# Products with the values of two chunks in one burst, image keys kept in DRAM, and another deal of the projections

### What is the reference?

```python
q = split_heads(x @ w_q)                       # x: (32, 256, 640)
k, v = split_heads(text @ w_k), split_heads(text @ w_v)   # text: (32, 248, 1024)
out_text = merge_heads(softmax(q @ k.T / sqrt(32)) @ v)
k_ip, v_ip = split_heads(ip_h @ w_k_ip), split_heads(ip_h @ w_v_ip)   # ip_h: (32, 8, 1024)
out_ip = merge_heads(softmax(q @ k_ip.T / sqrt(32) + mask_ip(bbox)) @ v_ip)
out = (out_text + out_ip) @ w_out + b_out + x
```

### Which lines change?

Products with the values are done for chunk 0 alone, then for chunks 1 and 2 together, then for 3 and 4 together, into the two halves of the `pv` bank. `probsT` has two slots. To make room, the image keys of all batches are written to DRAM in batch 0 and loaded back batch by batch into two slots. The projections are dealt out anew, but for batch 0, which keeps its first steps. The wait for a free stack moves from VectorE to SyncE. The bias moves to another place, and the setup writes the image keys by batch.

```diff
 
     WORK = [
-        ([("q", 0, 0, 5)], [("k", 0, 0, 5)]),
-        ([("k", 0, 5, 8), ("v", 0, 0, 2)], [("v", 0, 2, 6)]),
-        ([("v", 0, 6, 8), ("q", 1, 0, 3)], [("q", 1, 3, 5), ("k", 1, 0, 3)]),
+        ([("q", 0, 0, 5)], [("k", 0, 0, 8)]),
+        ([("q", 1, 0, 5)], [("v", 0, 0, 4)]),
+        ([("v", 0, 4, 8)], [("k", 1, 0, 3)]),
         ([("k", 1, 3, 8)], [("v", 1, 0, 4)]),
-        ([("v", 1, 4, 8)], [("q", 2, 0, 5)]),
-        ([("k", 2, 0, 5)], [("k", 2, 5, 8), ("v", 2, 0, 2)]),
-        ([("v", 2, 2, 6)], [("v", 2, 6, 8), ("q", 3, 0, 3)]),
+        ([("v", 1, 4, 8)], [("q", 2, 0, 5), ("k", 2, 0, 3)]),
+        ([("k", 2, 3, 8)], [("v", 2, 0, 4)]),
+        ([("v", 2, 4, 8)], [("q", 3, 0, 3)]),
         ([("q", 3, 3, 5), ("k", 3, 0, 4)], [("k", 3, 4, 8), ("v", 3, 0, 1)]),
         ([("v", 3, 1, 5)], [("v", 3, 5, 8), ("q", 4, 0, 2)]),
         ([("q", 4, 2, 5), ("k", 4, 0, 3)], [("k", 4, 3, 8)]),
     ]
     BLOCKS = {"q": DB, "k": CB, "v": CB}
-    ORDER = [(kind, n) for halves in WORK for half in halves for kind, n, at, _ in half if at == 0]
+    WORK_FIRST = [
+        ([("q", 0, 0, 5)], [("k", 0, 0, 5)]),
+        ([("k", 0, 5, 8), ("v", 0, 0, 2)], [("v", 0, 2, 6)]),
+        ([("v", 0, 6, 8), ("q", 1, 0, 3)], [("q", 1, 3, 5), ("k", 1, 0, 3)]),
+    ] + WORK[3:]
+
+    def order_of(work):
+        return [(kind, n) for halves in work for half in halves for kind, n, at, _ in half if at == 0]
+
+    def ends_of(work):
+        return [[[(kind, n) for kind, n, _, end in half if end == BLOCKS[kind]] for half in halves] for halves in work]
+
+    ORDER, ORDER_FIRST = order_of(WORK), order_of(WORK_FIRST)
     ITEMS = len(ORDER)
     HI_ITEMS = sum(kind != "v" for kind, _ in ORDER)
 
 
-    ENDS = [[[(kind, n) for kind, n, _, end in half if end == BLOCKS[kind]] for half in halves] for halves in WORK]
+    ENDS, ENDS_FIRST = ends_of(WORK), ends_of(WORK_FIRST)
...
+    def probs_slot(g):
+
+        return g % 2
...
+    BURSTS = {0: (0,), 1: (), 2: (1, 2), 3: (), 4: (3, 4)}
...
+    k_ip_dram = nc.dram_tensor("k_ip_dram", (P, B, CHUNKS, 2, IP), F32, kind="Internal").ap()
...
-        kip = sb("kip", [P, CHUNKS, 2, B * IP], F32R)
-        qk = sb("qk", [P, QK_SLOTS, 4, S], F32R)
+        kip = sb("kip", [P, 2, CHUNKS, 2, IP], F32R)
...
-        probsT = sb("probsT", [P, QB, HC, S])
+        AT = (QK_SLOTS - 1) * 4 * S
+        with nc.sbuf_tensor("ip_keys", [P, AT + B * CHUNKS * 2 * IP], F32R) as room:
+            ip_keys = room[:, AT:AT + B * CHUNKS * 2 * IP].rearrange("p (b c j i) -> p b c j i", c=CHUNKS, j=2, i=IP)
+        qk = sb("qk", [P, QK_SLOTS, 4, S], F32R)
+        probsT = sb("probsT", [P, 2, QB, HC, S])
...
+                def load_k_ip(b, odd):
+
+                    sp.dma_start(kip[:, odd, :, :, :].bitcast(F32), k_ip_dram[:, b, :, :, :]).then_inc(
+                        k_ip_loaded[odd], 16)
+
...
-                        if got:
-                            cb, _, c = got
-                            sp.wait_ge(pv_out, chunk_number(cb, c) + 1)
+                        for c in BURSTS[got[2]] if got else ():
+                            cb = got[0]
+                            sp.wait_ge(pv_out, chunk_number(cb, got[2]) + 1)
                             sp.dma_start(attn_dram[cb, :, c, :], attnT[:, c % 2, :]).then_inc(attn_saved[c % 2], 16)
                         if first(b) and s == 2:
                             sp.wait_ge(w_split, ROWS_DVE)
                             sp.wait_ge(w_split_late, len(ROWS_POOL))
-                            sp.dma_start(probsT[ROWS:P, 0, :, :], key_rows).then_inc(key_rows_loaded, 16)
+                            sp.dma_start(probsT[ROWS:P, 1, 0, :, :], key_rows).then_inc(key_rows_loaded, 16)
+                            sp.wait_ge(acc_free, CHUNKS)
+                            sp.dma_start(k_ip_dram, ip_keys.bitcast(F32)).then_inc(k_ip_saved, 16)
...
+                        if s == 7 and cur and not last(b):
+                            if first(b):
+                                sp.wait_ge(k_ip_saved, 16)
+                            else:
+                                sp.wait_ge(kip_copied, CHUNKS * b)
+                            load_k_ip(b + 1, (b + 1) % 2)
...
+                            if started(QB * (chunk_number(b, c) - STACKS + 1)):
+                                sp.wait_ge(scoresT_done, QB * (chunk_number(b, c) - STACKS + 1))
...
+                    if first(b) and item == ("q", QK_SLOTS - 1):
+                        act.wait_ge(k_ip_saved, 16)
...
                 def attention(chunk):
 
-                    if not chunk:
+                    if not chunk or not BURSTS[chunk[2]]:
                         return
-                    cb, _, c = chunk
-                    act.wait_ge(pv_done, chunk_number(cb, c) + 1)
-                    if started(saved_count(cb, c) - 16):
-                        act.wait_ge(attn_saved[c % 2], saved_count(cb, c) - 16)
-                    nc.scalar.activation(attnT[:, c % 2, :], pv[:, 0:S], ACT.Copy).then_inc(pv_out, 1)
+                    cb, _, end = chunk
+                    act.wait_ge(pv_done, chunk_number(cb, end) + 1)
+                    for c in BURSTS[end]:
+                        if started(saved_count(cb, c) - 16):
+                            act.wait_ge(attn_saved[c % 2], saved_count(cb, c) - 16)
+                    n = len(BURSTS[end])
+                    nc.scalar.activation(attnT[:, 0:n, :], pv[:, 0:n * S].rearrange("p (c q) -> p c q", c=n), ACT.Copy) \
+                        .then_inc(pv_out, n)
...
-                    if t == 0 and started(g):
-                        act.wait_ge(pv_done, g)
-                    nc.scalar.activation(probsT[:, t, :, :], scoresT[:, :, :], ACT.Exp).then_inc(probsT_done, 1)
+                    if t == 0 and started(g - 1):
+                        act.wait_ge(pv_done, g - 1)
+                    nc.scalar.activation(probsT[:, probs_slot(g), t, :, :], scoresT[:, :, :], ACT.Exp).then_inc(probsT_done, 1)
...
-                        if started(QB * (chunk_number(b, c) - STACKS + 1)):
-
-                            dve.wait_ge(scoresT_done, QB * (chunk_number(b, c) - STACKS + 1))
+                        if c == 0 and first(b):
+                            dve.wait_ge(k_ip_first, 1)
+                        elif c == 0:
+                            dve.wait_ge(k_ip_loaded[b % 2], 16 * ((b + 1) // 2))
                         nc.vector.tensor_copy(qk[:, stack_slot(turn, c), 2:4, TEXT:S],
-                                              kip[:, c, :, bass.ds(b * IP, IP)].bitcast(F32)).then_inc(kip_copied, 1)
+                                              kip[:, b % 2, c, :, :].bitcast(F32)).then_inc(kip_copied, 1)
...
                 def values(chunk):
 
-                    if not chunk:
+                    if not chunk or not BURSTS[chunk[2]]:
                         return
-                    cb, _, c = chunk
-                    g = chunk_number(cb, c)
-                    pe.wait_ge(probsT_done, QB * (g + 1))
-                    if c in (0, CHUNKS // 2):
-                        pe.wait_ge(acc_free, freed(cb, ("v", 1 if c == 0 else 3)))
-                    if c == 0:
+                    cb, _, end = chunk
+                    burst = BURSTS[end]
+                    pe.wait_ge(probsT_done, QB * (chunk_number(cb, end) + 1))
+                    if burst[0] == 0:
+                        pe.wait_ge(acc_free, freed(cb, ("v", 1)))
                         pe.wait_ge(v_ip_loaded, 16 * (cb + 1))
-                    if started(g):
-                        pe.wait_ge(pv_out, g)
-                    for t in range(QB):
-                        for h in range(HC):
-                            col = (HC * c + h) * DH
-                            mm = nc.tensor.matmul(pv[DH * h:DH * (h + 1), 0:S], v[:, t, col:col + DH],
-                                                  probsT[:, t, h, :], start=(t == 0), stop=(t == QB - 1))
-                    mm.then_inc(pv_done, 1)
+                    if CHUNKS // 2 in burst:
+                        pe.wait_ge(acc_free, freed(cb, ("v", 3)))
+                    if started(chunk_number(cb, burst[0])):
+                        pe.wait_ge(pv_out, chunk_number(cb, burst[0]))
+                    for c in burst:
+                        for t in range(QB):
+                            for h in range(HC):
+                                col = (HC * c + h) * DH
+                                mm = nc.tensor.matmul(pv[DH * h:DH * (h + 1), c % 2 * S:(c % 2 + 1) * S],
+                                                      v[:, t, col:col + DH],
+                                                      probsT[:, probs_slot(chunk_number(cb, c)), t, h, :],
+                                                      start=(t == 0), stop=(t == QB - 1))
+                    mm.then_inc(pv_done, len(burst))
...
-                        before, after = WORK[s] if cur else ((), ())
```

(70 more changed lines are left out.)

### What did one profiled run look like?

The page is one execution under the profiler, slowest core; times in us unless marked ns, Lnnn a source line. Parts: engine busy times, 40 slices in busy tenths (PEclk is TensorE's granted clock), DMA queues, the critical chain, the costliest instruction groups (busy, mean ns, idle before and its releaser), DMA issues.

```text
span 2020.8 us, 45650 instructions
## 1 busy us (share of the span) xinstructions
PE 1994.3 (99%) x16568; PEld 1868.5 (92%) x16568; DVE 1185.6 (59%) x3265; ACT 1210.9 (60%) x4093; POOL 669.5 (33%) x1447
## 2 busy tenths in 40 slices
PE   8999999999999999999999999999999999899999
PEld 7899999999999999999999999999999998799999
DVE  7666666666665665666666656666666666533333
ACT  7566666666666666666666666666666666411111
POOL 0333333333333333333333333333333333233322
PEclk9999999999999999999999999999999999999999
DMA  8777777777777777777777777777777777576665
GB/s 314 140 112 119 122 121 121 127 126 122 121 122 123 127 124 121 123 120 126 127 124 122 122 119 126 124 120 122 120 113 111 120 122 145 154 235 225 234 218 184
DMA packets 165423, 283.83 MB, mean 140 GB/s; under 512 B 14016, under 2 KB 117696, under 8 KB 161120
## 3 DMA queue, kind: packets, MB, share of 16 engines
q1 hardware_dynamic: 164928, 280.88, 72.5%
q10 hardware_dynamic: 288, 0.26, 0.0%
HBM read 112.66 MB, written 42.60 MB: 77 GB/s over the span
## 4 chain that ended last, share of the span: by engine, by line
PE 89%; DMA 5%; DVE 2%; ACT 2%; issue 1%; SPq 1%; POOL 0%; ACTq 0%; DVEq 0%; POOLq 0%
PE acc L896 67%; PE pv L984 7%; PE scores L999 7%; PE scoresT L1014 7%; DMA stacked<-qk 4%; ACT scores L638 1%; DMA x_in<-in_x_dram 1%; PE acc L925 0%; SPq L412 0%; DVE neg_max L804 0%; PE scoresT L940 0%; DMA spare<-in_L_xattn_w_k_ip_dram 0%; DVE wv_lo L731 0%; DVE stacked L857 0%; PE pv L925 0%
## 5 line engine op out<-in xcount | busy, mean ns | idle before, releaser
L638 ACT ACTIVATE scores<-scores,neg_max 128x248 f32<-128x248 f32 x1280 | 564.9, 442 | 302.5 <-DVE neg_max L804 299.8
L684 ACT ACTIVATE probsT<-scoresT 128x1024 f32<-128x1024 f32 x320 | 332.2, 1038 | 196.8 <-PE scoresT L1014 196.7
L518 POOL TENSOR_TENSOR shift<-neg_max,logs 128x8 f32<-128x8 f32 x320 | 65.0, 203 | 1059.3 <-ACT logs L651 936.1
L804 DVE TENSOR_REDUCE neg_max<-scores 128x4 f32<-128x992 f32 x320 | 377.7, 1180 | 0.0
L896 PE MATMUL acc<-cT_hi,wk_lo 128*128 128x248 f32 (+1 forms) x1304 | 360.4, 276 | 0.0
L896 PE MATMUL acc<-cT_hi,wk_hi 128*128 128x248 f32 x1280 | 357.0, 279 | 0.0
L896 PE MATMUL acc<-cT_lo,wk_hi 128*128 128x248 f32 x1280 | 353.1, 276 | 0.0
L896 PE MATMUL acc<-wv_hi,cT_hi 128*128 128x320 f32 x1024 | 324.3, 317 | 0.5 <-DVE wv_lo L731 0.4
L896 PE MATMUL acc<-wv_hi,cT_lo 128*128 128x320 f32 x1024 | 316.8, 309 | 0.0
L896 PE MATMUL acc<-wv_lo,cT_hi 128*128 128x320 f32 x1024 | 316.6, 309 | 0.0
L638 ACT ACTIVATION_READ_ACCUMULATOR scores<-scores,neg_max 128x1 f32 x1280 | 264.3, 207 | 0.0
(11 more groups left out here) (128 smaller groups left out, 4110.1 us busy)
## 6 DMA issues: line engine op xcount, KB each, us to landing
stacked<-qk SPq DMA_DIRECT2D x480, 256.0 KB, 6.1
ctx_in<-in_ctx_cols_dram SPq DMA_DIRECT2D x32, 1024.0 KB, 6.7
x_in<-in_x_cols_dram SPq DMA_DIRECT2D x32, 640.0 KB, 9.3
attn_dram<-attnT SPq DMA_DIRECT2D x160, 128.0 KB, 4.5
late<-attn_dram SPq DMA_DIRECT2D x30, 640.0 KB, 7.1
late<-in_x_dram SPq DMA_DIRECT2D x30, 640.0 KB, 5.0
out_dram<-x_in SPq DMA_DIRECT2D x16, 640.0 KB, 6.1
out_dram<-ctx_in SPq DMA_DIRECT2D x15, 640.0 KB, 6.0
```

The lines of the kernel that those rows point to most:

```text
L518: nc.gpsimd.tensor_tensor(shift[:, r, :, :], neg_max[:, r, :, :], logs[:, r, :, :], ALU.subtract).then_inc(shift_step, 1)
L638: ins = nc.scalar.activation(scores[:, h, 0:TEXT], scores[:, h, 0:TEXT], ACT.Exp, bias=neg_max[:, r, 0, h:h + 1], accum_out=sums[:, r, 0, ...
L684: nc.scalar.activation(probsT[:, t, :, :], scoresT[:, :, :], ACT.Exp).then_inc(probsT_done, 1)
L804: nc.vector.tensor_reduce(neg_max[:, r, 0, :], scores[:, :, 0:TEXT], AX.X, ALU.max, negate=True).then_inc(max_done, 1)
```

### What were the times without the change?

| what | value |
|---|---|
| median time of 3 runs | 2021.76 us (2020.41 to 2022.73) |
| time of the profiled execution | 2022.69 us |
| its span | 2020.8 us |
| TensorE busy (PE) | 1994.3 us, 99% |
| VectorE (DVE) / ScalarE (ACT) / GpSimd (POOL) busy | 1185.6 / 1210.9 / 669.5 us |
| TensorE's share of the chain that ended last | 89% |

### What was expected?

TensorE was taken to bound the kernel. Fewer bursts were to save 64 x 0.35 = 22 us, and the image-key store in batch 0 to cost perhaps 1 or 2 us, giving 2000 us, range 1994 to 2006.

### Faster or slower?

The edit saved 0.93% of the run time.

The changed kernel takes 2003.35 us (2001.76 to 2003.86) against 2022.15 us of before in the same runs: a ratio of 0.9907, 95% interval 0.989 to 0.9924. The profiled execution took 2001.76 us, its span is 1999.8 us. It is the fastest of the four, 1.6 us under their median, while the profiled execution of before (2022.69 us) is 0.5 us above its median.

A forecast was written before the change was run, and what follows sets the result against it.

The forecast's parts named there:

- TensorE alone sets it: Whole kernel: TensorE busy 299.91 of 300 us, so only its own spending moves the end, unless a new wait appears.
- 0.09 us at entry: Before a burst of products with the values: it starts at 1003.78 instead of the due 1003.69, 0.09 us lost.
- 0.10 us after the exit: Behind a burst: the next projection's second matmul starts 0.22 us later instead of 0.12, 0.10 us lost.
- run-out: End of a burst: 0.15 to 0.2 us of its 1.00 us pass before a matmul of another kind may begin.
- The new deal of the projections: Projections dealt out anew over the steps: claimed to keep every step near 5 us; no cost given.
- the 22 us of the forecast: Whole kernel: the same 160 chunks in 96 bursts, 64 fewer at 0.35 us each, all on the path.
- strongest way to slower: Steps with doubled bursts: TensorE waits about 1 us in each for scores or stacks, 64 us against 22 gained, giving 2064 us.
- the store of the image keys: Batch 0: storing some 1.3 MB to DRAM may cost 1 or 2 us.
- the usual 6.1 us from issue to landing of a stack: Loads of stacked keys: two steps or more before use against 6.1 us to landing, so enough slack.

### Why was the prediction right, and which terms were off?

**What sets the time.** The forecast said that TensorE alone sets it, busy 299.91 of 300 us, so only its own spending counts. That held in the steady part: after the change it is busy 299.98 of 300 us at a full clock. The kernel went from 2022.15 to 2003.35 us, inside the range of 1994 to 2006 us.

**The main cause.** The kernel got faster because TensorE turns less often from the projections (fp32r, 128 columns of the array) to the products with the values (plain fp32, four products of 32 columns side by side) and back: three bursts of these products a batch instead of five, 64 fewer in all. The changed kernel with five bursts put back, and everything else kept, took 2021.76 us, the time of before (2021.74 us in the same runs); with four bursts 2012.53 us; with three 2003.35 us. A usual batch took 52.26, 51.93 and 51.63 us.

**The size of one burst's overhead.** The forecast took 0.09 us at entry, 0.10 us after the exit and 0.15 to 0.2 us of run-out, the time from the end of a burst's streaming to the next matmul of another kind. Entry and exit are as said; the run-out is 0.13 us, since a double burst takes 1.87 us where two single ones take 2.00. So a merged pair saves some 0.32 us in place and not 0.35. Over the whole kernel it was less: 18.4 us between the five bursts and the three (2021.76 to 2003.35 us), 0.29 us for each of the 64 pairs, against the 22 us of the forecast (64 times 0.35), also because the kernel with three bursts has a few more batches that run longer than the usual 51.63 us. The Trainium skill, "TensorEngine Tiling (Array Packing)", Key Properties, says that changing the tiling mode drains TensorE. The 0.13 us agree with such a drain, but no run here parts the tiling from the kind of data, since both change together.

**The new deal of the projections.** The forecast treated it as harmless, as it keeps each step near 5 us, and gave it no price. With it, all other moves and five bursts, the usual batch stays at 52.26 us (52.29 before), and only the few longer batches are rarer, 3.7 us over thirty batches in one profile of each. Yet the gain of the bursts hangs on it. The changed kernel with the old deal put back took 2022.62 us: a step without a burst then holds 4.0 us of TensorE work, while VectorE and ScalarE are done with the maximum and the exponentials of its scores only 4.24 us after their start, and late starts there and in the next short step cost 0.66 us a batch, as much as the double bursts save. The forecast's strongest way to slower looked for waits in the steps that grew, 1 us each; none came there. With the old deal they come in the steps that shrink, and the new deal is what prevents them: in step 0 it leaves 5.03 us between two scores.

**The cost in the first batch.** The forecast gave the store of the image keys 1 or 2 us, without working it out. This is the term that was most off in proportion: the first burst starts 3.4 us later (85.01 against 81.62 us), and the store issued in the setup instead puts it at 80.63 us and the kernel at 1997.58 us, 5.8 us less than with the late store by the medians, 4.4 us by the profiled spans. In the profiles of the kernels with four bursts and with the old deal, both with the late store, the first burst came at 86.82 and 88.54 us. The store was issued just ahead of 1664 KB of loads and of the stacks that TensorE needed next; the slowest stack took 15.8 us to land, TensorE waited 4.04 us, and the granted clock was 0.55 to 0.59 in the 8 us around and after that wait. The forecast held the usual 6.1 us from issue to landing of a stack against two steps or more, some 10 us; but that is a median, and the slowest stack of the first batch took 12.6 us, and TensorE waited 1.40 us for it, before the change already. The Trainium skill, "DMA: Bandwidth & Descriptors", Queues, rings and completion order, says that each DMA engine takes the descriptors of a queue in the order of the ring. The late stacks agree by and large: all of these transfers were issued by SyncE, and the store landed at 60.58 us, the context at 64.11, the queries at 68.18 and the stacks behind them at 66.70 to 71.25.

**The sum.** By the medians the merged bursts give 18.4 us, and everything else together gives nothing (2021.74 against 2021.76 us with five bursts). That nothing is a loss and a gain of like size. With the early store the kernel is 24.2 us faster than before (2021.74 to 1997.58); if the parts add up, 5.8 us of that come from the other moves, and the late store takes 5.8 us away again. Of this gain the profiles show about 3.7 us in rarer long batches and 1.0 us ahead of the first burst (80.63 against 81.62 us); the rest is not placed. So the forecast took 22 us for 18.4, gave 1 or 2 us to a store that costs about 5.8, and had no gain from the other moves. Its own terms from 2021.76 us give 2001 to 2002 us, not the 2000 it named. The mechanism of the bursts was right; that the total came within 3.4 us of the measured 2003.35 is partly luck, as two terms that it had too small or not at all cancel.

### What carries over to other kernels?

When an engine is full all the time, look at the starts of its instructions where it changes from one kind to another: here each round trip cost 0.32 us of pace that no wait shows, and doing two chunks a trip gave 0.9%. Work taken out of a step must be paid for with other work if a chain on other engines (here 4.24 us from the scores to the end of their exponentials) runs through that step; otherwise the saving turns into waits, here of the same size. Before placing a one-time transfer, look at what is issued behind it: the same 1280 KB cost 5.8 us more by the medians (4.4 us of the profiled span) at 51 us, ahead of stacks that TensorE needed next, than at 41 us.

### What did the runs show that had not been expected?

- A short wait costs more than itself: the groups behind the late starts of 0.29 and 0.15 us took another 0.11 us each before the matmuls were back at their pace.
- With a wait of 4.04 us in the first batch, until 71.30 us, the granted clock was 0.55 and 0.59 in the stretches of 70 to 74 and 74 to 78 us; with a wait of 0.49 us at the same place it stayed at 1.00. The length of the wait does not settle it alone: behind waits of 1.9 to 2.3 us near 57 us the clock of 58 to 62 us was 0.57 to 0.73 in five of the six kernels and 1.00 in the sixth (the one with the old deal).
- The batch with five single bursts and the new deal took 52.26 us, 0.03 us less than before, and only two of its thirty periods were above 52.27 us, while seven of before were 52.45 us or more, in one profile of each: before the change there were late starts now and then even with five bursts. Which of the moved pieces (the deal, the second probsT slot, the wait) removed them was not tried. In one such batch of before the scores started 0.28 us late and the group behind them took 0.10 us more.
